# A fifth chunk of the next batch is built in the mix, and the weight product moves to the first run of turned tiles

## The diff under test

Chunk 4 is added to the chunks of the mix, as a group of its own, between the transposes of the last diagonal blocks and the turning of the first phase's sums; on VectorE this puts its addition and multiplication ahead of the first norm. The first group of the window keeps chunks 5 and 6 and loses chunk 4. The weight product moves from behind the fourth row of the mix to behind the ninth, directly ahead of the turned tiles.

```diff
-IN_MIX = ((0, 1), (2,), (3,))
-FIRST = 4
+IN_MIX = ((0, 1), (2,), (3,), (4,))
+FIRST = 5
...
-            ("rows", 0, [8, 9, 10, 11]), ("weight",),
-            ("rows", 0, [12, 4]), ("rows", 1, [0, 1, 2]),
-            turn((2, 3), (3, 3), (2, 4)), turn((3, 4), (2, 5), (3, 5)), ("chunks", [0, 1]),
+            ("rows", 0, [8, 9, 10, 11, 12, 4]), ("rows", 1, [0, 1, 2]),
+            ("weight",), turn((2, 3), (3, 3), (2, 4)), turn((3, 4), (2, 5), (3, 5)), ("chunks", [0, 1]),
...
-            diagonals(8), ("turn_y",), ("norm", 0),
+            diagonals(8), ("chunks", [4]), ("turn_y",), ("norm", 0),
...
-    groups = chunk_groups(FIRST, 0, chunks)
+    groups = chunk_groups(FIRST, 2, chunks)
...
-                for group in chunk_groups(FIRST, 0, chunks) if b else chunk_groups(0, 1, chunks):
+                for group in chunk_groups(FIRST, 2, chunks) if b else chunk_groups(0, 1, chunks):
```

## What the kernel has to compute

```python
def L0(x, W, U, w_scale):
    Ws = 0.5 * (W + jnp.swapaxes(W, -1, -2))
    A = jax.nn.sigmoid(U @ U.T)
    K = Ws * A[None, :, :]
    d = jax.lax.rsqrt(jnp.maximum(K.sum(axis=-1), 1e-12))
    K = K * d[:, :, None] * d[:, None, :]
    return w_scale * jnp.einsum('bnm,bmc->bnc', K, x)

def L1(input, adj, weight, bias):
    support = jnp.einsum('bnf,fo->bno', input, weight)
    return jnp.einsum('bmn,bmo->bno', adj, support) + bias

x = layernorm(x + L0(x, adj, U, w_scale))
x = layernorm(x + L1(x, adj, weight, bias))
```

## Baseline

| | |
|---|---|
| median of three runs | 866.06 us (864.64 to 870.96) |
| profiled execution, own time | 872.58 us |
| profiled execution, span | 870.7 us |
| TensorE (PE) busy | 834.6 us, 96% |
| VectorE (DVE) busy | 569.6 us, 65% |
| ScalarE (ACT) busy | 317.7 us, 36% |
| GpSimd (POOL) busy | 247.6 us, 28% |
| chain that ended last | PE 84%, DMA 10%, DVE 3% |

### One profiled run, no edit

One profiled execution on the slowest core, in us unless ns is written; L12 is line 12 of the kernel. 1 busy time (PEld: TensorE's weight loads), 2 busy tenths in 40 slices (PEclk: granted clock), 3 DMA queues, 4 the chain that ended last, 5 costly groups with the idle time before them and its releaser, 6 DMA issues.

```text
span 870.7 us, 13615 instructions
## 1 busy us (share of the span) xinstructions
PE 834.6 (96%) x4904; PEld 423.1 (49%) x4904; DVE 569.6 (65%) x1548; ACT 317.7 (36%) x672; POOL 247.6 (28%) x163
## 2 busy tenths in 40 slices
PE   4899999999999999999989999999999999999996
PEld 3454445553455534555335544455445553455533
DVE  4981379646796378863778637875489646896246
ACT  4563233441334423434234332353234441444300
POOL 1520048200580007700256003740048100670000
PEclk9999999999999999999999999999999999999998
DMA  8990988659867698568965689765997759850861
GB/s 335 420 340 16 354 333 287 240 176 369 303 218 290 213 375 281 181 271 274 384 221 192 245 301 373 260 230 173 361 338 258 291 172 371 303 168 2 270 237 24
DMA packets 79841, 227.56 MB, mean 261 GB/s; under 512 B 38688, under 2 KB 38816, under 8 KB 63392
## 3 DMA queue, kind: packets, MB, share of 16 engines
q1 hardware_dynamic: 79328, 226.65, 71.8%
q10 hardware_dynamic: 448, 0.07, 0.0%
HBM read 222.50 MB, written 4.19 MB: 260 GB/s over the span
## 4 chain that ended last, share of the span: by engine, by line
PE 84%; DMA 10%; DVE 3%; SPq 1%; issue 1%; POOL 0%; ACT 0%; DVEq 0%
PE ps_a L564 24%; PE ps_o L617 21%; DMA rows<-in_adj 10%; PE ps_t L546 9%; PE ps_t L481 7%; PE ps_c L546 4%; PE ps_c L481 4%; PE ps_a L502 3%; PE ps_o L697 2%; PE ps_v L502 2%; PE ps_o L628 2%; PE ps_v L603 1%; PE ps_o L481 1%; PE ps_c L522 1%; SPq L336 1%; PE ps_c L510 1%
## 5 line engine op out<-in xcount | busy, mean ns | idle before, releaser
L454 POOL TENSOR_TENSOR shared<-shared,rows 128x1024 f32<-128x1024 f32 (+7 forms) x140 | 226.2, 1616 | 496.7 <-ACT shared L786 444.6
L617 PE MATMUL ps_o<-rows,xs 128*64 128x512 f32 x896 | 215.0, 606 | 1.3 <-issue 0.9
L740 ACT ACTIVATE ps_a<-ps_a 128x512 f32<-128x512 f32 (+2 forms) x188 | 89.4, 518 | 251.0 <-PE ps_a L502 251.0
L564 PE MATMUL ps_a<-rows,shared 128*64 128x512 f32 x640 | 176.4, 600 | 0.0
L856 DVE TENSOR_TENSOR rows<-rows,ps_t 128x512 f32<-128x512 f32 (+3 forms) x195 | 111.5, 608 | 29.3 <-PE ps_t L481 29.3
L481 PEld LDWEIGHTS ps_t<-ident,rows 128*128 128x128 f32 x669 | 73.1, 143 | 85.9 <-issue 57.8
L617 PEld LDWEIGHTS ps_o<-rows,xs 128*64 128x64 f32 x896 | 56.5, 137 | 111.4 <-issue 111.4
L867 DVE SCALAR_TENSOR_TENSOR rows<-rows,ps_a 128x512 f32<-128x512 f32 (+2 forms) x188 | 106.9, 604 | 2.2 <-ACT ps_a L740 0.8
L481 PE MATMUL ps_t<-ident,rows 128*128 128x128 f32 x669 | 98.5, 285 | 9.5 <-DMA rows<-in_adj 4.9
L564 PEld LDWEIGHTS ps_a<-rows,shared 128*64 128x64 f32 x640 | 50.1, 136 | 92.0 <-issue 85.2
L764 ACT COPY shared<-ps_t 128x512 f32<-128x512 f32 x64 | 34.5, 595 | 146.8 <-PE ps_t L546 146.8
(11 more groups left out here) (126 smaller groups left out, 846.5 us busy)
## 6 DMA issues: line engine op xcount, KB each, us to landing
rows<-in_adj SPq DMA_DIRECT2D x128, 1024.0 KB, 7.0
rows<-in_adj SPq DMA_DIRECT2D x128, 512.0 KB, 7.8
rows<-in_adj SPq DMA_DIRECT2D x64, 256.0 KB, 9.0
xs<-in_x SPq DMA_DIRECT2D x8, 512.0 KB, 6.8
out<-xs SPq DMA_DIRECT2D x7, 512.0 KB, 3.8
out<-xs SPq DMA_DIRECT2D x2, 128.0 KB, 2.1
out<-xs SPq DMA_DIRECT2D x4, 64.0 KB, 1.7
rows<-in_L_gnn_U SPq DMA_DIRECT2D x1, 128.0 KB, 2.2
```

Of the source, the lines that this page charges most:

```text
L454: pool.tensor_tensor(acc, acc, rows[:, place(j, par), lo * P:hi * P], ALU.add).then_inc(acc_step, 1)
L564: product = pe.matmul(ps_a[C * half:C * half + C, phase, :], z[:, i], moving, start=first, stop=True, skip_group_check=True)
L617: last = pe.matmul(ps_o[C * q:C * q + C, h, :], xs[:, par, m, :], rows[:, place(m, par), g * CW:(g + 1) * CW], start=(m == spread_order[0] ...
L740: act.activation(gated(b, c), gated(b, c), ACT.Sigmoid).then_inc(gate_done, 1)
```

## A guess before measuring

TensorE bounds the steady part. Per batch, window 1.8 us later, less 0.7 of work and 0.25 for switches, about 0.85; half a microsecond returned; seven times 0.35, about 2.5 us, gives 868.5 us, range 863.5 to 873.5.

## On the chip

The edit cost 0.58% of the run time.

The kernel takes 873.42 us after the change and 868.69 us before (medians of 20 runs each): a ratio of 1.0058, 95% interval 1.0044 to 1.0073. That is 4.7 us, or 0.68 us in each of the seven batches that build chunks of a next one.

What follows compares the result with a forecast made beforehand.

Steps and rivals of the forecast that it cites:

- The direction: Whole kernel: slower, 868.5 us; chances 0.04 for faster by over 1%, 0.89 within 1%, 0.07 slower by over 1%.
- the weight product's move: TensorE in the mix: saves two 64-wide/128-wide switches, at most a quarter microsecond in each of seven batches, about 1.8 us.
- The terms on VectorE's order: VectorE before the window: chunk 4's addition and multiplication precede the first norm, starting it near 307.8 instead of 305.91.
- the time that was to come back at the rows: TensorE's waits for reloaded rows in the window: later TensorE waits less, half a microsecond per batch returned.
- Chunk 4 delays the norm by 1.9 us and the window's start by 1.8: VectorE: the first norm ends near 314.9 instead of 312.98; the window starts 1.8 us later.
- The window holds 0.7 us less: TensorE's window: chunk 4's four transposes and gate product leave, so plus 1.1 per batch, about 0.85 after the switches.

## Review

### Why the prediction was wrong

The time predicted was 868.5 us, 2.4 us above the median of before as it then stood; measured was 873.42 us, 4.7 us above that of before. The direction held, although one of the change's two parts had the wrong sign: the weight product's move, forecast to save 1.8 us, cost about 4.8 us by itself. The terms on VectorE's order held in the main. One term failed, the time that was to come back at the rows.

**Main cause.** The change moves a transfer that its diff does not name. The weight product, done later, ends the second norm of the batch before later, and the store of that batch goes out at 20.4 us behind the mix's first product instead of 16.1: no longer into an empty stretch but just ahead of 24 reloads of rows of the adjacency, for which TensorE waits in the window. The first of them then lands 6.09 us behind its issue instead of 4.48. With the store alone put behind the window, the changed kernel took 869.36 us, a ratio of 1.0017 instead of 1.0058, so 0.41% of the loss of 0.58% goes with the store's place. With the weight product's move alone the ratio was 1.0055, and with the store also behind the window 0.9976; there TensorE's waits for rows fell from 1.4 to 0.8 us per batch (0.7 in the kernel before). The rest of the loss comes with chunk 4, whose place delays the first norm and with it the window's start.

| kernel before, with | ratio | interval |
|---|---|---|
| the whole change | 1.0058 | 1.0044 to 1.0073 |
| the whole change, store behind the window | 1.0017 | 0.9994 to 1.0040 |
| the weight product's move alone | 1.0055 | 1.0032 to 1.0077 |
| the same, store behind the window | 0.9976 | 0.9961 to 0.9992 |
| chunk 4 in the mix alone | 1.0036 | 1.0012 to 1.0060 |
| 1.45 us more work ahead of the first norm | 1.0036 | 1.0016 to 1.0056 |
| the store alone held back to 20.3 us | 1.0024 | 0.9997 to 1.0051 |

Step by step:

- *The moved weight product saves TensorE two switches between 64-wide and 128-wide work, at most a quarter of a microsecond per batch.* The saving was right, a little small: the window's first piece came 0.31 us earlier with this move alone, and the ratio was 0.9976 once the store was out of the way (2.1 us over seven batches). As the price of the whole move it was wrong: the move also releases the store later, and the ratio of the move alone was 1.0055.
- *Chunk 4 delays the norm by 1.9 us and the window's start by 1.8.* The mechanism was right: the window's first piece waited 1.10 us for the norm instead of 0.19. The size was somewhat too large: with chunk 4 alone moved, the norm and the first piece came 1.6 us later (norm 37.24 against 35.67, piece 44.39 against 42.84). Chunk 4's sigmoid began 0.16 us before the copies of the diagonal blocks had ended, and not behind them. In the whole change, with the saved switches counted in, both came 1.3 us later.
- *The window holds 0.7 us less, so 0.85 us per batch are lost before anything comes back.* The window did give 0.66 back; what was left was 0.61, not 0.85.
- *Half a microsecond per batch comes back, since the transfers run without a gap, so that the rows land when they did and a later TensorE waits less.* This step failed. The 0.68 us measured per batch, against 0.61 us that TensorE was late, leave nothing that came back; TensorE's waits for rows fell only from 0.7 to 0.6 us per batch. With the store behind the window the changed kernel lost only about 0.2 us per batch (1.0017 over seven batches), so by the times some 0.4 of the 0.61 does come back where the store is out of the way, and its place among the reloads takes that again. The prediction put the effect of the moved weight product on the transfers at nothing, without asking what it releases. Nor do the rows land when they did. Row 8, the one waited for, landed at 62.44 us behind the first product instead of 61.61; it is fetched when a piece of the same window frees it, 0.62 us later here. With the store behind the window it still landed at 62.09. Putting 1.44 us of delay into the kernel before made it land 0.78 us later, yet only 0.45 us per batch was paid there: a delay is given back in part, as the row moves less than TensorE does.

Chunk 4 behind the run of the diagonal blocks still costs something by itself: 1.0036 alone, or the difference of 1.0017 to 0.9976.

What stays open:

- The exact price of the collision is 0.24% alone (an interval that includes none), 0.41% in the changed kernel, 0.79% beside the weight product's move. That it depends on how late TensorE is anyway fits, but is not shown.
- In the changed kernel the path from the store to the time is not seen in the traces: TensorE waits 0.6 us per batch for rows with the store at either place, in one execution each. The 0.41% rests on the medians.
- Building chunk 4 before the last row of the phase gave 1.0044, and with the store moved as well 1.0092: there taking the store away lost time, against the two pairs above. That place of chunk 4 delays a set of reloads by 0.9 us, so a gain was not to be had; the loss is not explained. Nor was the late store tried in the kernel before alone.

### What to carry to other kernels

When a step moves, follow it to the transfers that it releases, through every engine on the way, and look at what stands in the queue at the new time: a small store that was free in an empty stretch (the first reload landed 4.48 us behind its issue) delayed the loads behind it in a full one (6.09 us). A delay is given back only as far as what is waited for does not move with it, so check who issues that transfer and what else is in its queue before counting on slack. And put an experiment's edit to the same question: a place that frees one engine may hold back a set of loads.

### What was not expected of the hardware

A 512 KB store in 256-byte packets held the transfer engines for about 2.4 us at 218 GB/s, where the reloads behind it run at 420. The first reload behind it landed 1.2 to 1.3 us later. How much of that was left at the end of the run differs. With the store alone held back, the last of the 24 reloads landed 0.65 us later (54.63 against 53.98) and row 8, behind two more rows, 0.84 us later (62.45 against 61.61). In the changed kernel the two landed 0.56 and 0.35 us later than with the store behind the window (54.14 against 53.58, 62.44 against 62.09).

A late row can cost more than its wait. In two of the ten profiles the granted clock fell from 2.4 to 1.2 GHz for 3.4 us in the steady part, each time within 0.6 us of the end of the longest wait of TensorE there, both for a row: 2.19 us in the kernel before and 2.45 us with the weight product's move alone. In the other eight no wait there was longer than 1.62 us, and the clock stayed up. The batch in which it fell took 107.0 us in the kernel before, the five others behind the first 102.3 to 104.1. That the wait brought the fall about fits these rows; no run tested it.
